# Splitting off the last 96 columns of the first array tile in a packed attention product

**Profiler page.** The page is one execution under the profiler, slowest core; times in us unless marked ns, Lnnn a source line. Parts: engine busy times, 40 slices in busy tenths (PEclk is TensorE's granted clock), DMA queues, the critical chain, the costliest instruction groups (busy, mean ns, idle before and its releaser), DMA issues. The chain is left out here.

```text
span 1673.9 us, 38272 instructions
## 1 busy us (share of the span) xinstructions
PE 1588.6 (95%) x14048; PEld 1105.9 (66%) x14048; DVE 1448.8 (87%) x2773; ACT 1372.5 (82%) x3186; POOL 936.8 (56%) x731
## 2 busy tenths in 40 slices
PE   4799889999999999999999999999999999999996
PEld 3565556676667766676677676677666777667664
DVE  4599889789888997899978899889998899887986
ACT  4588878769988798878988789887997879896794
POOL 6325524437745477534865359553694547856383
PEclk9899999999999999999999999999999999999998
DMA  9999885467884879748885579857788487885422
GB/s 213 224 240 220 210 223 179 110 175 181 249 245 129 186 190 271 225 117 186 228 266 174 153 177 239 268 165 162 188 253 258 131 186 193 263 263 141 106 89 101
DMA packets 357434, 325.52 MB, mean 194 GB/s; under 512 B 145792, under 2 KB 248192, under 8 KB 357248
## 3 DMA queue, kind: packets, MB, share of 16 engines
q1 hardware_dynamic: 353472, 322.55, 72.6%
q10 hardware_dynamic: 3776, 0.54, 0.3%
HBM read 245.38 MB, written 83.89 MB: 197 GB/s over the span
## 5 line engine op out<-in xcount | busy, mean ns | idle before, releaser
L1881 PE MATMUL bank<-ring_hi,w_sb 128*128 128x512 f32 x2368 | 787.8, 398 | 16.3 <-issue 12.1
L1666 ACT ACTIVATE probs<-probs,shift 128x512 f32<-128x512 f32 x1024 | 730.3, 719 | 44.8 <-DVE shift L1768 44.2
L1768 DVE CUSTOM_DVE_ANT_0 probs<-bank,mask_l 128x512 f32<-128x512 f32 x1024 | 654.6, 678 | 96.5 <-PE bank L1942 81.2
L1551 POOL TENSOR_TENSOR w_sb<-w_raw,w_sb 128x512 fp32r<-128x512 f32 x320 | 413.5, 1299 | 447.2 <-ACT w_sb L1623 446.9
L1784 DVE STREAM_TRANSPOSE turned_p<-probs 128x2048 f32<-128x2048 f32 x256 | 588.3, 2302 | 60.8 <-ACT probs L1666 44.2
L1881 PEld LDWEIGHTS bank<-ring_hi,w_sb 128*128 128x128 f32 x2368 | 444.0, 189 | 138.9 <-issue 38.3
L1881 PE MATMUL bank<-ring_lo,w_sb 128*128 128x512 f32 x1184 | 467.9, 395 | 0.0
L1942 PE MATMUL bank<-k_stack,q_stack 96*128 96x512 f32 x1024 | 354.7, 416 | 18.2 <-DMA q_stack<-q_hi_d 7.1
L1962 PE MATMUL bank<-turned_p,v_all 32*32 32x512 f32 x8192 | 292.7, 604 | 13.0 <-issue 7.0
L1942 PEld LDWEIGHTS bank<-k_stack,q_stack 96*128 96x128 f32 x1024 | 189.6, 191 | 141.4 <-issue 61.3
L1881 PEld LDWEIGHTS bank<-ring_lo,w_sb 128*128 128x128 f32 x1184 | 224.3, 189 | 50.6 <-issue 5.9
(11 more groups left out here) (75 smaller groups left out, 967.2 us busy)
## 6 DMA issues: line engine op xcount, KB each, us to landing
w_raw<-w_d SPq DMA_DIRECT2D x144, 256.0 KB, 3.9
q_stack<-q_hi_d SPq DMA_DIRECT2D x128, 256.0 KB, 4.3
w_raw<-in_L_xattn_Wo_dram SPq DMA_DIRECT2D x128, 256.0 KB, 3.3
q_hi_d<-part_hi SPq DMA_DIRECT2D x64, 256.0 KB, 3.5
q_lo_d<-part SPq DMA_DIRECT2D x64, 256.0 KB, 3.8
q_stack<-q_lo_d SPq DMA_DIRECT2D x64, 256.0 KB, 4.2
v_all<-v_d SPq DMA_DIRECT2D x256, 64.0 KB, 2.8
out_dram<-y_sb SPq DMA_DIRECT2D x32, 512.0 KB, 4.7
```

The lines of the kernel that those rows point to most:

```text
L1551: nc.gpsimd.tensor_tensor(w_sb[:, n % NW, 1, :, :], w_raw[:, n % NW, 1, :, :], w_sb[:, n % NW, 0, :, :].bitcast(F32), ALU.subtract).then_i ...
L1666: nc.scalar.activation(probs[:, st % 2, h, :], probs[:, st % 2, h, :], ACT.Exp, scale=-1.0, bias=shift[:, g % 2, i:i + 1], accum_out=sums[ ...
L1768: nc.vector.tensor_tensor_reduce(out=probs[:, st % 2, h, :], in0=S_ps[h][:, :], in1=mask_l[:, lb, :], scale=-1.0, scalar=HIGHEST, op0=ALU. ...
L1881: mm = nc.tensor.matmul(C[c][:, :], w_sb[:, n_w, (1, 0, 0)[third], d % 4, :], (hi, lo, hi)[third], start=(n == 0), stop=(n == 23))
```

**Starting point.**

| what | value |
|---|---|
| median of three runs | 1674.74 us (1672.28 to 1677.13) |
| span of the profiled execution | 1673.9 us |
| VectorE busy | 1448.8 us (87%) |
| ScalarE busy | 1372.5 us (82%) |
| GpSimd busy | 936.8 us (56%) |
| scores on TensorE, line 1942 | 354.7 us, 1024 records |
| granted TensorE clock, in tenths, by 40 slices of the span | 9 in all but two, which have 8 |

**Task.**

```python
q = hidden_state @ Wq + bq                       # 8 x 512 x 1024
k = encoder_hidden_state @ Wk + bk               # 8 x 512 x 256
v = encoder_hidden_state @ Wv + bv
# 8 groups (KVH), 4 heads of queries in each (GROUPS), 32 numbers a head (HD)
scores = jnp.einsum('bkgld,bksd->bkgls', q, k) * scale + mask
attn = jax.nn.softmax(scores, axis=-1)
out = jnp.einsum('bkgls,bksd->bkgld', attn, v)
out = out.transpose(0, 3, 1, 2, 4).reshape(b, l, H)
x = out @ Wo + bo + hidden_state
return (x - mu) * jax.lax.rsqrt(var + EPS) * gamma + beta
```

**Patch.** In rounds one to three (jj below 3) the call on tile (c, r) = (0, 0) takes only its first 416 columns. The remaining 96 columns are computed by a second call on the same tile, with the same weights, after the other 15 tiles' calls of the round. Round four is as it was. A step has 67 calls in place of 64, and the same number of columns.

```diff
@@
+PV_TAIL = 96
@@
+                    def product(j, r, a, b, start, stop):
+                        c = j % 4
+                        probs_of_j = turned_p[32 * r:32 * (r + 1), j, g % 2:g % 2 + LT, :, :].rearrange("p a h c -> p (a h c)")
+                        return nc.tensor.matmul(PV_ps[r][32 * c:32 * (c + 1), a:b],
+                                                v_all[32 * r:32 * (r + 1), g % 2, HD * j:HD * (j + 1)],
+                                                probs_of_j[:, a:b], start=start, stop=stop)
+
                     for jj in range(4 * n // PV_PARTS, 4 * (n + 1) // PV_PARTS):
+                        first = L - PV_TAIL if jj < 3 else L
                         for c in range(4):
                             for r in range(4):
-                                j = 4 * jj + c
-                                mm = nc.tensor.matmul(PV_ps[r][32 * c:32 * (c + 1), :],
-                                                      v_all[32 * r:32 * (r + 1), g % 2, HD * j:HD * (j + 1)],
-                                                      turned_p[32 * r:32 * (r + 1), j, g % 2:g % 2 + LT, :, :]
-                                                      .rearrange("p a h c -> p (a h c)"),
-                                                      start=(jj == 0), stop=(jj == 3))
+                                mm = product(4 * jj + c, r, 0, first if (c, r) == (0, 0) else L, jj == 0, jj == 3)
+                        if first < L:
+                            mm = product(4 * jj, 0, first, L, False, False)
```

**Estimate beforehand.** TensorE was taken to bound the kernel. A saving of 0 to 0.17 us a group, likeliest 0.1, times 64 gave 6.4 us, some lost to waits on other engines: 1669 us, range 1660 to 1681.

**Outcome.** Run time stayed within half a per cent, up by 0.34%.

The change made the kernel slightly slower: a median of 1680.93 us (1672.0 to 1688.38, 20 runs) against 1674.93 us (1669.92 to 1680.87, 20 runs), ratio 1.0034 with a 95% interval of 1.0021 to 1.0047. By the ratio that is 5.7 us, between 3.5 and 7.9. The profiled execution, at 1674.85 us, is one of five that took 1672.0 to 1674.9 us, while the other 15 took 1679.0 to 1688.4 us and none lies between, so its span says nothing against this, and what makes the slower 15 slower is in no trace. What the trace shows is the step itself.

The account below looks back on a forecast made before the run.

Parts of the forecast that it names:

- The kernel is bound by TensorE and the product with values counts mostly in full: Whole kernel: TensorE busy 1588.6 of 1673.9 us, product with values 292.7 us; what changes there mostly reaches the end.
- The short call delays the first tile by about 0.1 us a round: At round boundaries: two loads of 103 ns ahead of 0.08 us streams make the first tile ready about 0.1 us later.
- The queue of calls stands on the first tile: Between rounds: the in-order queue waits until the first tile starts, then stands again for the second, another 0.2 us.
- the whole saving of 0.07 to 0.12 us, twice a step: At the last two boundaries: no second stand of the queue, so a period of 0.95 to 1.0 us, not 1.07.
- read as the start of the bulk: Start of round two: other tiles' weight loads were said to come in bulk only from 528.17 us, 0.2 us late.
- The way to the other side that was named: At 192 boundaries: short calls add two queue stands a round and save none, 0.05 us each, 9.6 us: 1684 us.

**Why the prediction was wrong.**

A step of the product with values issues four rounds of calls onto 16 tiles of the array; a call leaves two records. From round two on the first tile starts each round alone, and most others start later in close order, here called the bulk. The forecast was 1669 us, a gain of 6; measured was a loss of 5.7 us (3.5 to 7.9), the median at 1680.93 us, just inside the range that ended at 1681 and on the wrong side. The main cause: the short calls make each of the 64 steps of the product with values 0.052 us longer, 3.3 us in all, because tiles that had started their next round early no longer do. The other 2.4 us are of the size that the instructions added inside the step cost when put there alone.

**The kernel is bound by TensorE and the product with values counts mostly in full: not contradicted.** TensorE is busy 95% of the span before and after. A step that was 0.05 us longer only because the tiles were issued in alternating order, with no instruction added, cost 2.0 us (-0.5 to 4.5); 64 times 0.05, 3.2 us, lies in that interval, and so does no cost at all.

**The short call delays the first tile by about 0.1 us a round: right.** Its round two starts at 0.961 us in place of 0.857, round three at 1.926 in place of 1.714.

**The queue of calls stands on the first tile, so the time at which that tile starts sets when the queue reaches the others, and its delay shortens the second and third boundary from 1.07 to 0.95 or 1.0 us: this step failed.** The bulk of the other tiles starts rounds two, three and four at 1.083, 2.157 and 3.231 us after the step's start, as before the change (1.083, 2.156, 3.230). It did so too, within 0.003 us, when only round one was split, when the short call had 256 columns, and when alternate rounds were issued backwards so that another tile went first. The period is 1.073 us each time, and the whole saving of 0.07 to 0.12 us, twice a step, falls. The load 1.045 us into the step of the kernel before (528.17 us on the timeline), which was read as the start of the bulk, is that of a single tile ahead of it; the bulk's loads begin 0.034 us later. What the starts show in place of the first tile: the load that heads the bulk comes 0.618 us after the start of the record 33 places before it in the order of issue, which is the second record of a tile of the bulk itself. From a tile's first record in the bulk to its second are 0.451 us; 0.451 and 0.618, with 0.004 from load to start, make the 1.073. The Trainium skill, TensorEngine Tiling (Array Packing), section Key Properties, says that different tiles can load weights and multiply in parallel; the trace agrees for what runs (16 records at a time), while the starts show that the order of issue still ties them together.

**What was left out: tiles that start ahead of the bulk, and the two records that a short call puts between the rounds.** In the kernel before, 2, 3 and 4 tiles (with the first one) start rounds two, three and four ahead of the bulk, each follower's load 0.62 us after the second record of the tile ahead of it. With the short call the first tile alone is ahead: 33 places before the second tile's load there now stands that tile's own second record (started at 0.460 us, load at 1.079) and no longer the first tile's (0.429 and 1.045). The first tile's lateness is not the reason. With a short call of 256 columns it starts round two at 0.860 us, as early as before the change (0.857), and no tile follows it early; with the tiles in alternating order it starts at 0.995 us and one tile does, at 1.048. The bulk starts one tile every 0.0167 us, so with 15 tiles in it in place of 12 the last one starts 0.05 us later, and the step takes 4.50 us in place of 4.45. With round one alone split, 13 tiles are in the last bulk and the step takes 4.47 us, one more tile's 0.017 us. 64 times 0.052 is 3.3 us: the larger part of the loss. The longer step is in both traces of the changed kernel; that its 3.3 us reach the end whole is worked out, not measured.

**What was not thought of: the step's own instructions.** The six records that the short calls add are twelve instructions with their weight loads. Waits long met, put inside the step of the kernel before, with not one call or column more and the step at 4.45 us, cost 2.7 us (0.2 to 5.0) at 9 instructions a step and 5.2 us (3.0 to 7.4) at 15. As many instructions as the change adds, put between the steps, did not cost: 1669.82 us against 1673.06. So it is where they stand that costs, and 2.4 us of the change's 5.7, what the longer step leaves, are of the size that 12 instructions would cost by these two runs. What the traces show of such a loss lies in steps that are held up near their end while nothing visible is waited for; with the change the same five steps are held up in two profiles, the one near 654 us taking 5.56 and 5.49 us in place of 4.50. In the kernels with 9 or more instructions added to the step 5 to 8 steps are held up after 300 us, in those with none 1 to 4.

These hold-ups are waits for instructions. In 48 of the 49 held-up steps of eleven profiles the work that comes late begins at the edge of one of the 16,384-byte packets that bring TensorE's instructions, 256 to a packet, and it goes on 1.2 to 1.7 us after that packet has landed; edges that hold nothing up are crossed 10 to 12 us after the landing in the median. A step that runs through 256 instructions can't hold two edges; in longer steps it happened 17 times, and 16 of these were held up. The Trainium skill, Runtime: NRT & Kernel Launch, section Instruction fetch mechanics, says that instructions come in blocks of 16 KiB, 256 of them, and that crossing a block is mostly hidden; the packets' size agrees, and most edges cost nothing, but here a step spends a whole block in 4.5 us, and some are held up, by 0.3 to 2.7 us with the change. How much of the 2.4 us they are stays open: the profiled executions of the changed kernel took 1674.85 and 1672.91 us, under the medians of 1680.93 and 1677.8, and the kernel before has 6.8 us of hold-ups in its one profile, the changed one 6.1 and 4.1. A step with fewer than 256 instructions wasn't tried.

**The way to the other side that was named** was 1684 us, by a queue that stands twice more at each of 192 boundaries, 0.05 us each. The bulk's starts did not move at all; that it was near the measured time is luck. The chance given to a slowdown, 0.24, was too low for a forecast that rested on an unproven reading of what the queue waits for.

**What to carry to other kernels.**

Where many short operations are issued in order onto parallel parts, read when the bulk starts in several rounds before delaying or splitting the first one: if the period is the bulk's own, only the number of parts that slip in ahead of it can be gained or lost. Line up each late start with the records a fixed number of places before it, since a queue can be waiting for an old record and not for the one at its head. Splitting a call costs instructions too, and in a stretch that issues some 60 a microsecond a dozen more can cost nearly as much as the longer step itself; try them as plain waits at the same place to get their price alone. Changes of a few tenths of a per cent need the length of the undisturbed step from the trace, since a single profile's span can point the other way, as here (1673.0 us after, 1673.9 before).

**What the runs showed of the hardware.**

- With 16 tiles of 32x32 and 512 columns of float32 the bulk restarts every 1.073 us, though a tile alone repeats every 0.858 us (the first tile before: 0.857, 1.714, 2.573). Where the queue stood at a boundary, the next tile's load came 0.61 to 0.62 us in the median after the start of the record 33 places before it in the order of issue (two records a call), whichever tile went first: 1.045 after 0.429 us in the kernel before, 1.079 after 0.460 in the changed one, 2.009 after 1.391 with round one alone split.
- TensorE goes over the edge between two packets of instructions no sooner than 1.2 us after the next packet has landed; steps of 256 to 271 instructions in 4.5 us came there too early in 48 of 594 cases and lost 0.1 to 4.4 us.
- Waits long met ahead of the scores made the kernel faster, by 4.3 us (1.8 to 6.7) with 12 instructions a group and 6.2 us (3.9 to 8.7) with 31. Fewer steps were held up (2 and 1, against 4). The cause is open; with the change in place 31 of them did not help (1679.28 us).
- A wait that is long met is free for the step's length: up to 15 of them at three boundaries left it at 4.45 us. What they cost came in rare hold-ups of up to 4 us.
